# Attention with the softmax inverses spread by a broadcast transpose and a shifted schedule, and a last ffn split over four engines in one block with a ring of eight inputs

### What does this kernel compute?

```python
# attention
scores = jax.nn.softmax(xq @ xk * scale, axis=-1)
out = (scores @ xv).transpose(0, 2, 1, 3).reshape(batch, seq_len, -1)
return out @ Wo
...
# _L1_ffn_ref: every expert runs on every position; its weight is how often the gate chose it over all positions
gate = jnp.einsum('bsd,ed->bse', x, gate_w) + gate_b
_, idx = jax.lax.top_k(gate, TOP_K)
counts = jnp.zeros((E,), dtype=x.dtype).at[flat_idx].add(1.0)
expert_out = jax.nn.relu(jnp.einsum('bsd,ehd->bseh', x, expert_w) + expert_b)
out = jnp.einsum('bseh,e->bsh', expert_out, counts) / total
...
x = x + 0.5 * _L1_ffn_ref(_layernorm(x, axis=-1), ...)   # the last ffn
```

### What does the change do?

In the attention ScalarE's copy of the sums goes: VectorE transposes them straight out of PSUM, and the transpose back reads `inv` through a broadcast, in place of the copy that spread it. The three parts of the division are issued three slots earlier, and several entries of `ATTENTION_AT` move by one to three slots. The last ffn becomes one unrolled block over all 16 batches, with eight input buffers and two output buffers. Its expert products become three fp16 matmuls each (high x high, high x low, low x high), with weights scaled by 1024 and split by two more VectorE operations in the second `expert_weights`. VectorE folds the even experts; ScalarE does relu of the odd ones and GpSimd adds those; VectorE joins the two sums. ScalarE also normalises and makes the high half, VectorE the low half, and GpSimd keeps the power and the shift.

```diff
 ATTENTION_AT = {
-    "values": (1, 3, 8, 9), "output": 4, "x2": 4,
-    "stats1": 5, "aggr1": 9, "xn1": 11, "turn1": 16, "evac1": 16, "ffn": 17, "squares": 21, "ffn_b": 22,
-    "squares_b": 22, "sqrt": 25, "resid": 25, "stats2": 27, "aggr2": 29, "xn2": 31, "turn2": 36, "evac2": 36,
-    "gate": 37, "gate_in": 37, "gate_top": 38, "gate_count": 44,
-    "project": (37, 38, 39, 40, 41, 43, 44, 46, 47, 48, 50, 51, 54, 57, 59, 60), "high_lag": 3, "low_lag": 2,
-    "denominators_lag": 3,
-    "maxima": 5,
+    "values": (0, 1, 7, 8), "output": 4, "x2": 4, "stats1": 5, "aggr1": 8, "xn1": 11, "turn1": 16, "evac1": 17,
+    "ffn": 18, "squares": 19, "ffn_b": 22, "squares_b": 22, "sqrt": 25, "resid": 25, "stats2": 27, "aggr2": 29,
+    "xn2": 31, "turn2": 36, "evac2": 35, "gate": 37, "gate_in": 37, "gate_top": 41, "gate_count": 45,
+    "project": (37, 38, 39, 40, 41, 42, 45, 46, 47, 49, 50, 51, 53, 56, 59, 60), "high_lag": 3, "low_lag": 2,
+    "denominators_lag": 3, "maxima": 5,
 }
...
                 def divide(b, j, part):
                     if part == 0:
+                        if j < NG - 1:
+                            dve.wait_ge(S["dn"], 2 * ((NG - 1) * b + j + 1))
+                        else:
+                            dve.wait_ge(S["dd"], NT * (b + 1))
+                        ins = v.transpose(denT[:, :], ps[:, 7, :])
+                        ins.then_inc(S["den"], 1)
                         dve.wait_ge(S["den"], NG * b + j + 1)
-                        dve.wait_ge(S["dve"], mark(v.transpose(denT[:, :], den[:, :])))
                         div_done[0] = mark(v.reciprocal(inv[:, :], denT[:, 0:SEQ:32]))
                     if part == 1:
                         dve.wait_ge(S["dve"], div_done[0])
-                        dve.wait_ge(S["dve"], mark(v.tensor_copy(
-                            denT[:, :].rearrange("p (b i) -> p b i", i=32),
-                            inv[:, :].rearrange("p (b o) -> p b o", o=1).to_broadcast([P, SEQ // 32, 32]))))
-                        div_done[0] = mark(v.transpose(den[:, :], denT[:, :]))
+                        div_done[0] = mark(v.transpose(
+                            den[:, :], inv[:, :].rearrange("p (b o) -> p b o", o=1).to_broadcast([P, SEQ // 32, 32])))
                     if part == 2:
                         dve.wait_ge(S["dve"], div_done[0])
+                        dve.wait_ge(S["o"], NG * b + j + 1)
                         v.tensor_tensor(oT[:, j, :], oT[:, j, :], den[:, :], ALU.mult).then_inc(S["norm"], 1)
...
-                        if is_att(i) and s % NG == 2 and s > NG and t < 3:
-                            divide(i - 2, s // NG - 1, t)
+                        if is_att(i) and s % NG == 1 and s > NG and t:
+                            divide(i - 2, s // NG - 1, t - 1)
                         if is_old(i) and q < 3:
                             divide(i - 3, NG - 1, q)
...
-                def denominators(b, j):
-                    if j < NG - 1:
-                        act.wait_ge(S["dn"], 2 * ((NG - 1) * b + j + 1))
-                    else:
-                        act.wait_ge(S["dd"], NT * (b + 1))
-                    if NG * b + j:
-                        act.wait_ge(S["norm"], NG * b + j)
-                    a.copy(den[:, :], ps[:, 7, :]).then_inc(S["den"], 1)
...
-                            if s > NG and s % NG == 1 and g == 2:
-                                denominators(i - 2, s // NG - 1)
...
                         numerators(i - 2, NG - 1)
-                        denominators(i - 2, NG - 1)
...
-def expert_weights(nc, tag, w, cnt_acc, ew):
...
-                wait(v.tensor_scalar(share[:, :], share[:, :], 0.5 / (BATCH * SEQ * TOPK), None, ALU.mult))
-                v.tensor_tensor(ew["w"][:, :, :], w["ew"][:, :, :],
-                                share[:, :].rearrange("p (e o) -> p e o", o=1).to_broadcast([P, EXPERTS, D]), ALU.mult)
+                wait(v.tensor_scalar(share[:, :], share[:, :], 0.5 * scale / (BATCH * SEQ * TOPK), None, ALU.mult))
+                wait(v.tensor_tensor(ew["w"][:, :, :], w["ew"][:, :, :],
+                                     share[:, :].rearrange("p (e o) -> p e o", o=1).to_broadcast([P, EXPERTS, D]), ALU.mult))
+                if split:
+                    wait(v.tensor_copy(ew["hl"][:, 0], ew["w"][:, :, :]))
+                    v.tensor_tensor(ew["hl"][:, 1], ew["w"][:, :, :], ew["hl"][:, 0], ALU.subtract)
                 wait(v.tensor_tensor(ew["posb"][:, :], w["eb"][:, :], share[:, :], ALU.mult))
-                v.tensor_reduce(ew["sumb_all"][:, :], ew["posb"][:, :], AX, ALU.add)
...
+LAST_SCALE = 1024.0
...
+    AHEAD, OUT = 8, 2
...
-        x, y = sb("x", [P, GROUP, NT, D]), sb("y", [P, GROUP, NT, D])
+        x, y = sb("x", [P, AHEAD, NT, D]), sb("y", [P, OUT, NT, D])
         stats, mv = sb("stats", [P, 2, NT, 6]), sb("mv", [P, 2, NT, 2])
         veps, rstd = sb("veps", [P, 2, NT]), sb("rstd", [P, 2, NT])
-        xn, xnT = sb("xn", [P, 2, NT, D]), sb("xnT", [P, 2, SEQ])
-        acc = sb("acc", [P, 2, 2, SEQ])
+        nmean, shift = sb("nmean", [P, 2, NT]), sb("shift", [P, 2, NT])
+        xn = sb("xn", [P, 2, NT, D])
+        xnh, xnl = (sb(n, [P, 2, SEQ], F16) for n in ("xnh", "xnl"))
+        acc, rl = sb("acc", [P, 2, 2, SEQ]), sb("rl", [P, 2, EXPERTS // 2, SEQ])
...
+        def upto(name, b, n):
+            return PER[name] * b + n
+        def all_of(name, b):
+            return PER[name] * (b + 1)
         with nc.Block(no_gpsimd_drain=True) as block:
             @block.sync
             def _(sp):
-                for u in range(GROUP):
-                    sp.dma_start(x[:, u], x_in[u].rearrange("(t p) d -> p t d", p=P)).then_inc(S["x_in"], 16)
-                sp.wait_ge(S["x_in"], 16 * GROUP)
+                def load(b):
+                    sp.dma_start(x[:, b % AHEAD], x_in[b].rearrange("(t p) d -> p t d", p=P)).then_inc(
+                        S["x_in", b % AHEAD], 16)
+                for b in range(AHEAD):
+                    load(b)
+                for b in range(BATCH):
+                    sp.wait_ge(S["y"], all_of("y", b))
+                    sp.dma_start(x_out[b].rearrange("(t p) d -> p t d", p=P),
+                                 y[:, b % OUT]).then_inc(S["x_out", b % OUT], 16)
+                    if b + AHEAD < BATCH:
+                        load(b + AHEAD)
+                for k in range(OUT):
+                    sp.wait_ge(S["x_out", k], 16 * (BATCH // OUT))
+            @block.vector
+            def _(dve):
+                v, done = nc.vector, [0]
+                def mark(ins):
+                    done[0] += 1
+                    ins.then_inc(S["dve"], 1)
+                    return done[0]
+                def statistics(b):
+                    k = b % 2
+                    dve.wait_ge(S["x_in", b % AHEAD], 16 * (b // AHEAD + 1))
+                    for t in range(NT):
+                        n = mark(v.bn_stats(stats[:, k, t, :], x[:, b % AHEAD, t, :]))
+                    dve.wait_ge(S["dve"], n)
+                    for t in range(NT):
+                        n = mark(v.bn_aggr(mv[:, k, t, :], stats[:, k, t, :]))
+                    dve.wait_ge(S["dve"], n)
+                    v.tensor_scalar(nmean[:, k, :], mv[:, k, :, 0], -1.0, None, ALU.mult)
+                    v.tensor_scalar(veps[:, k, :], mv[:, k, :, 1], LN_EPS, None, ALU.add).then_inc(S["var"], 1)
+                def low(b):
+                    dve.wait_ge(S["xnh"], all_of("xnh", b))
+                    v.tensor_tensor(xnl[:, b % 2], ps[:, 4 + b % 2, :], xnh[:, b % 2], ALU.subtract).then_inc(S["xnl"], 1)
+                def expert(b, n):
+                    dve.wait_ge(S["ex"], upto("ex", b, 2 * n + 1))
+                    a = acc[:, b % 2]
+                    if n == 0:
+                        ins = v.tensor_scalar(a[:, 0, :], ps[:, 0, :], ew["negb"][:, 0:1], ew["sumb"][:, 0:1],
+                                              ALU.max, ALU.add)
+                    else:
+                        dve.wait_ge(S["ex_v"], upto("ex_v", b, n))
+                        ins = v.scalar_tensor_tensor(a[:, n % 2, :], ps[:, n % 2, :], ew["negb"][:, 2 * n:2 * n + 1],
+                                                     a[:, (n - 1) % 2, :], ALU.max, ALU.add)
+                    ins.then_inc(S["ex_v"], 1)
+                def sum_experts(b):
+                    dve.wait_ge(S["added"], all_of("added", b))
+                    dve.wait_ge(S["ex_v"], all_of("ex_v", b))
+                    v.tensor_tensor(acc[:, b % 2, 0, :], acc[:, b % 2, 1, :], rl[:, b % 2, 0, :],
+                                    ALU.add).then_inc(S["summed"], 1)
+                def residual(b):
+                    dve.wait_ge(S["sumT"], all_of("sumT", b))
+                    if b >= OUT:
+                        dve.wait_ge(S["x_out", b % OUT], 16 * (b // OUT))
+                    v.scalar_tensor_tensor(y[:, b % OUT], ps[:, 6 + b % 2, :].rearrange("p (t d) -> p t d", t=NT),
```

(194 more changed lines are left out.)

### What does the profiler show before the change?

The page is one execution under the profiler, slowest core; times in us unless marked ns, Lnnn a source line. Parts: engine busy times, 40 slices in busy tenths (PEclk is TensorE's granted clock), DMA queues, the critical chain, the costliest instruction groups (busy, mean ns, idle before and its releaser), DMA issues. The chain is left out here.

```text
span 2804.2 us, 38259 instructions
## 1 busy us (share of the span) xinstructions
PE 2236.9 (80%) x12868; PEld 958.4 (34%) x12868; DVE 1976.1 (70%) x4780; ACT 1439.9 (51%) x2730; POOL 1468.9 (52%) x1344
## 2 busy tenths in 40 slices
PE   2788988988898898898889864678778778786578
PEld 1223323332332333233233221445444444444333
DVE  4776777777677777767767522577877887876477
ACT  2266566656656665665666552456546555552000
POOL 3365565556556555655655331455566565663333
PEclk9699999999999999999999986788989989895689
DMA  2222111111211211121111001000000000000011
GB/s 104 52 47 48 35 27 47 42 35 37 48 35 25 48 40 37 31 53 32 28 44 39 12 4 46 4 12 13 9 12 13 8 16 9 9 9 5 27 53 45
DMA packets 73281, 86.79 MB, mean 31 GB/s; under 512 B 9216, under 2 KB 59520, under 8 KB 72960
## 3 DMA queue, kind: packets, MB, share of 16 engines
q1 hardware_dynamic: 73088, 84.37, 11.9%
HBM read 21.16 MB, written 12.58 MB: 12 GB/s over the span
## 5 line engine op out<-in xcount | busy, mean ns | idle before, releaser
L327 DVE TENSOR_REDUCE mS<-ps 128x1 f32<-128x512 f32 x1024 | 676.0, 680 | 326.4 <-PE ps L670 322.0
L464 ACT ACTIVATE pr<-ps 128x512 f32<-128x512 f32 x1024 | 583.2, 596 | 394.5 <-PE ps L654 382.4
L533 POOL TENSOR_TENSOR prs<-pr 128x512 f32<-128x512 f32 x384 | 484.8, 1279 | 336.4 <-ACT pr L464 336.4
L670 PE MATMUL ps<-kst,qst 96*128 96x512 f16 x1024 | 406.4, 398 | 59.2 <-DVE mS L327 46.5
L654 PE MATMUL ps<-qst,kst 97*128 97x512 f16 x1024 | 399.9, 393 | 50.9 <-ACT pr L464 48.9
L692 PE MATMUL ps<-pr,vt 128*32 128x512 f32 x2048 | 284.1, 628 | 0.1
L654 PEld LDWEIGHTS ps<-qst,kst 97*128 97x128 f16 x1024 | 99.5, 98 | 415.3 <-ACT pr L464 279.3
L537 POOL TENSOR_TENSOR terms<-terms 128x512 f32<-128x512 f32 x128 | 162.6, 1270 | 139.4 <-DVE terms L320 139.4
L320 DVE TENSOR_TENSOR terms<-ps,rope 128x512 f32<-128x512 f32 x256 | 172.6, 676 | 28.6 <-POOL lo L542 23.6
L542 POOL TENSOR_TENSOR lo<-terms,hi 128x512 f16<-128x512 f32 x128 | 148.2, 1158 | 65.9 <-ACT hi L435 65.9
L670 PEld LDWEIGHTS ps<-kst,qst 96*128 96x128 f16 x1024 | 101.8, 99 | 195.9 <-DVE mS L327 127.6
(11 more groups left out here) (258 smaller groups left out, 4370.8 us busy)
## 6 DMA issues: line engine op xcount, KB each, us to landing
qst<-hi SPq DMA_DIRECT2D x128, 128.0 KB, 2.4
kst<-hi SPq DMA_DIRECT2D x128, 128.0 KB, 2.4
qst<-lo SPq DMA_DIRECT2D x64, 128.0 KB, 2.4
kst<-lo SPq DMA_DIRECT2D x64, 128.0 KB, 2.4
x<-in_q SPq DMA_DIRECT2D x16, 256.0 KB, 2.8
rope<-in_rope SPq DMA_DIRECT2D x1, 4096.0 KB, 12.4
x<-yold SPq DMA_DIRECT2D x16, 256.0 KB, 2.3
m_x<-x SPq DMA_DIRECT2D x16, 256.0 KB, 2.7
```

The costliest lines, as they stand in the source:

```text
L327: v.tensor_reduce(mS[:, b % 2, t, s:s + 1], ps[:, 2 + n % 2, :], AX, ALU.max).then_inc(S["s_read"], 1)
L464: a.activation(pr[:, s % 2, g, :], ps[:, g % 2, :], ACT.Exp, scale=ATT_SCALE).then_inc(S["exp"], 1)
L533: g.tensor_tensor(prs[:, c, :], pr[:, 0, c, :], pr[:, 1, c, :], ALU.add).then_inc(S["prs"], 1)
L670: mm(ps[:, 2 + n % 2, :], qst[0:3 * DH, h, P * t:P * t + P], kst[0:3 * DH, h, :], start=True, stop=True).then_inc(S["s"], 1)
```

### What were the times without the change?

| quantity | value |
|---|---|
| time, 3 runs | median 2796.17 us (2795.63 to 2804.11) |
| profiled execution | 2806.0 us, span 2804.2 us, mean granted clock 0.907 |
| busy over the span | PE 80%, DVE 70%, ACT 51%, POOL 52% |
| attention, 930 to 1030 us | PE 88.68, DVE 72.51, ACT 60.42, POOL 57.10 us of 100 |
| attention, starts of fp16 128x512 matmuls in a row (L613) | 990.17, 990.39, 990.60 us |
| last ffn, 2680 to 2700 us | PE 18.70, DVE 16.21, ACT 1.17, POOL 9.36 us of 20 |
| last ffn, 2660 to 2680 us | PE 13.30, DVE 14.32, ACT 1.17, POOL 6.14 us of 20 |

### Faster or slower?

Run time went down by 3.6%.

The changed kernel took 2698.64 us (median of 4 runs, 2697.25 to 2700.62), the kernel before 2800.14 us beside it (2795.63 to 2805.87): a ratio of 0.9636, 95% interval 0.9619 to 0.9654, 101.5 us less. The forecast was 2754 us with 2722 to 2780 us as its range: the direction was right, and the gain was more than twice the 42 us of the sum.

The account below looks back on a forecast made before the run. The prediction took TensorE to bound the last ffn before and VectorE after, and neither VectorE nor ScalarE to bound the attention. It summed 2796 - 26 (last ffn) - 16 (attention) = 2754 us, range 2722 to 2780 us.

Parts of the forecast that it names:

- Step 1: Last ffn: bound moves from TensorE to VectorE, 9.76 us a batch falls to 8.0; 26 us saved in all.
- the allowance of 1.2 us for handoffs: Last ffn: handoffs between in-order streams lift a batch from VectorE's about 6.8 us of work to 8.0 us.
- The three small terms: Last ffn: no wait for four inputs saves 2 us, weight split adds 2.5, longer last chain through GpSimd adds 2.
- Step 2: Attention: removed VectorE and ScalarE copies, 43 and 38 us busy, bound nothing; only about 1 us an iteration counted.
- Step 3: Attention: fewer late maxima and the bank of the sums freed earlier give about 1 us for each of 16 iterations.
- Step 4: Attention: the moved schedule got no gain, only a risk of losing 3 us an iteration, 48 us in all.
- the way to a slower kernel: Attention: VectorE waits for TensorE's sums, shifted projections collide with maxima; 48 us lost, 2818 us; chance of slower 0.05.

### Why was the forecast wrong in size?

The forecast said: faster, 26 us from the last ffn and 16 us from the attention, 42 us in all, 2754 us. Measured was 2698.64 us against 2800.14 us, 101.5 us less. In the two profiled executions, 107 us apart, 38 us of it came from the last ffn and 70 from the attention, for which 16 had been forecast.

**The main cause.** The largest part of the gain is the attention's, and there the new division (without the two copies, its parts three slots earlier) and the new table of slots pay almost only together. The kernel before with the new division alone took 2785.74 us and with the new table alone 2793.25 us, both against 2800.17 us: 0.74 and 0.50 us less an iteration. With both an iteration fell from 98.44 to 93.96 us, 4.48 us, and the last output of the stage came 69.9 us earlier. What stood between them is one crowded place in VectorE's in-order stream, slots 37 to 42: three parts of the division, the gate's top two (VectorE's choice of two experts for each position) and the products of the projections. TensorE's next projection waits for these products. With the gate's top two and count put back from slots 41 and 45 to 38 and 44, and all else changed, the kernel took 2745.97 us, 47 us more; the wait for the product in one iteration was 1.83 us instead of 0.54. The kernel before with the new division and these two entries took 2752.59 us, 33 us less than with the division alone. So nearly half of the whole gain hangs on where two small pieces of VectorE's work stand; the top two take 1.2 us. The two were moved together, and their shares are not shown apart.

**Step 1, the last ffn: right in mechanism, its terms mis-sized.** It was said that TensorE bounds the stage, that the boundaries between blocks are in the 9.76 us a batch, and that VectorE would then carry the most with 6.8 us of work. VectorE was busy 106.55 us from 2562 to 2697 us, 6.7 us a batch, and TensorE 103.95 us, 6.5 us a batch. The term that was most off is the batch itself: 8.0 us were forecast, 7.52 us were measured in the middle and 7.24 us as the mean from the first output to the last (108.6 us over 15 steps). The batches were to save 28 us and saved 37.8 us; the allowance of 1.2 us for handoffs was 0.8. The three small terms (no wait for four inputs, the split of the weights, a longer last chain) were to cost 2.5 us together and together came to nothing: from the last m_xv to the first output it took 66.6 us before and 66.3 after, and from the last output to the end 3.8 and 4.1 us.

**Step 2, the copies in the attention: the price was set where it does not belong.** The forecast took 43 us of VectorE and 38 us of ScalarE as nearly free, since TensorE was busy 88% of the stage, and gave 1 us an iteration for them. With the old table that was right: both removed, and the division three slots earlier, saved 14.4 us. With the new table it was not: VectorE's copy alone put back cost 33 us, ScalarE's alone 24 us. VectorE was busy 735 us of 1000 before and 729 after, so the busy share did not tell these prices; what differs is what stands next to the copy in the stream.

**Step 3, where the 16 us were to come from: one of two reasons held.** The forecast named fewer late maxima and the bank of the sums freed earlier. The wait for the bank was 4.7 us in 1000 us before and 4.3 us after, with VectorE as its releaser instead of ScalarE: no gain. The waits of TensorE's score matmuls for the maxima did fall, from 21.8 to 6.6 us in 1000 us, about 1.5 us an iteration, more than the 1 us allowed for both reasons; with the division alone they were 13.1 us.

**Step 4, the table of slots: taken as a risk, not as a gain. This is the step that failed.** The attention was given 1 us an iteration, all for what the removed copies would free; the moved entries were given no gain and appeared only in the way to a slower kernel. The two together brought 4.48 us an iteration. The profile before had the sign: TensorE's projections by `wq` waited 32.0 us for `terms` in 1000 us. After, the same line waits 14.3 us; with the division alone it waited 27.5 us, with the division and the gate's two entries 14.5 us, and with the gate's entries put back in the changed kernel 27.5 us. With the gate's entries put back the wait for the maxima was 13.2 us instead of 6.6, and that for exp 32.3 us instead of 39.7, which nearly cancel. Groups by line from 400 to 1400 us, the division alone, and then the changed kernel with the gate's entries put back:

```profile
L605 PE MATMUL ps<-xnh,wq 128*128 128x512 f16 x160 | 66.2, 414 | 31.3 <-DVE terms L320 27.5 <-DVE gl L311 3.8
```

```profile
L598 PE MATMUL ps<-xnh,wq 128*128 128x512 f16 x160 | 68.6, 429 | 31.2 <-DVE terms L313 27.5 <-DVE gl L304 3.7
```

Both have a longer wait than the changed kernel, and both have a higher mean duration (414 and 429 ns against 381 ns after): part of these matmuls ran at the lower clock. That is the second half of the price. The granted clock stood at 1.2 GHz for 113 us between 230 and 1500 us with the gate's entries put back, and for 55 us in the changed kernel. 58 us more in some 13.4 iterations are 4.3 us an iteration, and the same matmuls started 0.42 us apart there instead of 0.215: at most 2.2 us an iteration. That, with 1.3 us of longer wait for `terms`, would account for the 3.4 us an iteration that this run lost; the split is an estimate, not tried by itself. The division alone shows the same from the other side: its waits were shorter than before (27.5 against 32.0 us for `terms`, 13.1 against 21.8 us for the maxima), but the clock stood at the lower level for 109 us instead of 79, and little of the gain was left. In the iteration shown with the gate's entries put back the clock fell at 960.2 us, in the 1.83 us wait that follows one of 0.89 us; in the changed kernel the same two waits were 0.89 and 0.54 us, and it did not fall there. The Trainium skill says on the page "TensorE: Matmul & The Clock Gate", section "What's actually happening", that a gate lets through only a part of the clock's pulses, set by how busy the engine has been; the trace agrees with a halving, as starts 0.215 us apart became 0.42 us apart behind the wait of 1.83 us.

**The way to a slower kernel** (VectorE waits in order for the sums, and the projections collide with the maxima, 3 us an iteration) named the right place but the wrong sign. The division alone did slow slots 36 to 43 by 1.46 us, but with the new table as well slots 37 to 43 fell from 14.04 to 12.25 us, and the waits for the maxima fell too.

**What stays open.** The other entries of the table (values, projections, squares, evacuations) are worth 1.75 us an iteration on top of the division and the gate's entries (95.71 against 93.96 us). Slots 8 to 15 fell from 10.45 to 9.23 us in the changed kernel; which entry does that was not tried. Slots 16 to 35 rose from 29.63 to 31.60 us, but only because 2.4 us moved from slot 36 into slot 35; slots 16 to 34 fell from 28.21 to 27.76 us. The move fits the second evacuation, ScalarE's copies of the transposed input, which went from slot 36 to 35; it was not tried by itself. How much of the lost time the lower clock makes is not shown by a run of its own. Nor was the last ffn taken apart by a run: its shares of 24 us for the boundaries and 12 us for the shorter step are read from the two traces.

### What carries over to other kernels?

Where several engines run in-order streams cut into slots, do not price an operation by its engine's busy share of the stage: lay the start times of one periodic operation out by slot, find the slots that are longest, and see what stands in front of the operation that the bounding engine waits for. Look at the slots on both sides of a border before a gain is given to a stretch: here 2.4 us of one stretch had only moved into its neighbour. Two changes that meet in the same slots have to be priced together; here they gave 0.74 and 0.50 us alone and 4.48 us as a pair. When the bounding engine is TensorE, a pause that a neighbour causes can cost more than its length, since the work behind it may run at the lower clock.

### What did the runs show of the hardware?

VectorE's copy that spreads the inverses lasted from 0.41 to 1.43 us before (median 0.43), and the tiny scaling of the means in the last ffn, 128x4, lasted 0.17 us at the start of the stage and 0.81 us here, in the changed kernel's timelines of VectorE and of GpSimd:

```profile
2579.67 0.81 DVE L1809 TENSOR_SCALAR f_nmean<-f_mv 128x4 f32<-128x4 f32 x1
2580.40 0.16 DVE L1810 TENSOR_SCALAR f_veps<-f_mv 128x4 f32<-128x4 f32 x1
```

```profile
2579.19 1.27 POOL L1911 TENSOR_TENSOR f_rl<-f_rl 128x512 f32<-128x512 f32 x1
```

The scaling starts while GpSimd adds relu tiles and ends with that addition, at 2580.48 and 2580.46 us; over 16 batches it was busy 11.8 us, 0.735 us each. The Trainium skill says on the page "SBUF — State Buffer", section "SBUF: two separate sides", that VectorE in a mode that uses both ports and GpSimd hold a pair of ports by an exclusive lock, so that the later of the two waits until the first is done; the trace agrees, as the end of one is the end of the other. So the additions moved to GpSimd were not free for VectorE: some 0.6 us (0.735 less 0.17) of its 6.7 us of work a batch are this wait. What it costs the 7.52 us step is not shown.

TensorE's fp16 matmuls 128x512 in a row started no closer than about 0.215 us in the traces of the two kernels, which makes three of them 0.65 us, against 0.97 us of busy time for one fp32 matmul of the same size in the last ffn before (124.4 us for 128).

VectorE's block transpose of fp32 128x512 took 0.706 us (median) straight out of PSUM and 0.696 us with its input read through a broadcast of the 128x16 inverses, against 0.702 and 0.711 us for the two transposes from SBUF before. So both copies could go without a slower transpose.
